# Attention and feed-forward on eight cores: projection jobs reordered, V scratch by head group, weights kept in bf16 in device memory

## The chip, the cores and the metric

The kernel runs on the 8 cores of one Trainium2 chip. Each core has a matrix engine (TensorE, PE in a profile), VectorE (DVE), ScalarE (ACT), GpSimd (POOL), SyncE (SP, which here only issues transfers), and 16 DMA engines. Device memory (HBM) holds inputs, outputs and scratch; SBUF holds tiles of 128 partitions, PSUM the results of matmuls. The metric is the device time of the slowest core in microseconds.

## The reference

```python
xn = layernorm(x)                           # x: 2 x 8192 x 2048
q, k = rope(xn @ Wq + bq, xn @ Wk + bk)     # 16 query heads, 4 key/value heads of 128
v = xn @ Wv + bv
attn = softmax(causal(q @ k.T / sqrt(128))) @ v
gate = (xn @ (Wg - 128).T) * s_gate         # weights are integers 0..255; 5632 hidden units
up = (xn @ (Wu - 128).T) * s_up
ffn = ((silu(gate) * up) @ (Wd - 128).T) * s_down
out = x + attn @ Wo + bo + ffn
```

Each core takes one batch element and a quarter of its query rows (every fourth), 2048 rows; keys and values of all 8192 rows are computed by each core.

## The kernel before

**Stages.** The rows come in 16 chunks of 512 (x tiles of 128 rows, four per chunk). For each x tile VectorE takes the statistics (ln_stats, L743) and normalizes (ln_norm, L754), TensorE transposes it in two halves (job T, L1171), and the halves go to xnT (evicted by VectorE, L860, or ScalarE, L1033). From a chunk come four V jobs (L1182) and four K jobs (L1177) of 16 matmuls each. A V job is evicted into a staging tile vst (two of them) and stored to v_scr. A K job is evicted by ScalarE into kb (L1025); VectorE ropes it (rope_end, L797 to L812), squares it for the norm (L822), and it is stored to kt_scr. A job KN (L1185) sums the squares of a chunk's four heads. Of each chunk POOL copies the core's own 128 rows to xoT.

After four chunks there are 512 own rows: a stage s. Its 16 Q jobs (L1195) take one query weight each, 1 MiB of f32 in memory, which POOL's queue loads and casts to bf16 into one of two buffers wqb. QN and CQ give a bound for the softmax. A unit is one head of one stage: pairs of key tiles S (scores, L1104), the exponential on ScalarE (L1011), the causal mask on POOL (L672), and AV (L1124). Keys and values come back through five ring slots (kring, vring). A finished unit is normalized (L836), transposed (AT) and kept. After stage 3's Q jobs the output jobs WO (L1204) follow, with output weights wob cast by POOL's queue in the same way; VectorE adds bias and x (tile xt) and SP stores the sum (acc_scr). The last 16 WO jobs stand behind all attention. Then come gate, up and down (L1073, L1081, L1227), twice 1024 rows, to the end.

**What sets the order.** `job_order()` lists the big jobs with small ones placed inside them: `(13, ("KN", r - 1, 0))` means ahead of matmul 13 of that job. `schedule()` weaves this list with the S and AV pairs by costs and due marks into one sequence, SEQ. Every engine's program walks SEQ in order and waits on semaphores, so an engine that waits holds all that it has behind. SP is such a program as well: x tiles, K and V stores, rings, tables and later stores pass it in SEQ's order. In chunk r the list was V 0 to 3, then K 0 to 3, with KN of chunk r - 1 in the first V; Q jobs of a stage stood behind its fourth chunk.

**The start.** SP loads six x tiles, the identity, mask, biases and scales (nine small transfers) and tables, while POOL's queue loads and casts wv and wk (four pieces each) and the first two query weights.

## Time and profile before

| | |
|---|---|
| three runs | 4143.77, 4607.17, 4812.53 us; median 4607.17 |
| profiled execution | 4150.89 us |
| its slowest core, span | 4149.3 us (cores 4107.5 to 4149.3) |
| TensorE busy | 3866.2 us (93%) |
| ScalarE, VectorE, POOL busy | 1478.0, 1423.8, 386.8 us |
| HBM read, written | 346.40 MB, 65.08 MB |
| DMA packets | 227744, of them 97640 under 512 B |

The span runs from the first instruction to the last of the slowest core. A busy share is an average over stages with different limits, so a stage has to be read by itself: which engine works in it, and which wait ends last. In a row of a group or of the timeline the bracket tells how long the engine sat idle before it, and what ended that. PEclk is the clock granted to TensorE as a share of 2.4 GHz; it is 1.0 at that level and 0.5 at 1.2 GHz.

### The profile page before, as it was taken

The page shows a single profiled execution, that of the slowest core. Times are in us where ns is not written, and L with a number is a line of the kernel's source. Part 1 is how long each engine was busy: PE and PEld are TensorE (multiplying, and loading weights), DVE is VectorE, ACT ScalarE, POOL GpSimd, SP SyncE. Part 2 cuts the span into 40 slices and gives each one's busy share as a digit, 9 for nine tenths or more (in the row PEclk, how much of TensorE's full clock was granted, in tenths as well). Part 3 has the DMA queues.
Part 4 walks back from the last instruction along what each step waited for, and adds up shares of the span by engine and source line. Part 5 has one row for each costly group of instructions (what it writes and reads, how often), then busy time and mean ns, then how long its engine had stood idle before and what let it go on. Part 6 is the DMA issues. An engine that isn't in the chain of part 4 may idle for free.

```text
span 4149.3 us, 66720 instructions; the slowest of 8 cores (4107.5 to 4149.3 us)
## 1 busy us (share of the span) xinstructions
PE 3866.2 (93%) x25236; PEld 2052.5 (49%) x25236; DVE 1423.8 (34%) x1999; ACT 1478.0 (36%) x1778; POOL 386.8 (9%) x910
## 2 busy tenths in 40 slices
PE   4768878999999998999999999999999999999998
PEld 2334444555566665666665444444444444444443
DVE  5756674555434423211011222222222222222221
ACT  1213335666677777888884000000000001010000
POOL 0002222222211111111111000000000000000000
PEclk8889899999999999999999999999999999999999
DMA  7464345334433145434344411111223211111222
GB/s 180 130 160 96 110 128 98 117 95 132 80 94 100 49 99 121 103 90 108 87 93 97 118 38 40 38 40 46 69 93 105 75 38 39 39 39 45 86 89 81
DMA packets 227744, 361.29 MB, mean 87 GB/s; under 512 B 97640, under 2 KB 134760, under 8 KB 219240
## 3 DMA queue, kind: packets, MB, share of 16 engines
q1 hardware_dynamic: 212456, 302.48, 24.8%
q0 software_dynamic: 14976, 54.53, 8.2%
q8 instruction: 210, 3.44, 0.3%
q14 instruction: 102, 0.84, 0.1%
HBM read 346.40 MB, written 65.08 MB: 99 GB/s over the span
## 4 chain that ended last, share of the span: by engine, by line
PE 82%; DVE 7%; DMA 6%; issue 3%; SPq 1%; ACT 1%; POOL 0%; DVEq 0%; ACTq 0%; POOLq 0%
PE P L1073 15%; PE P L1081 15%; PE P L1227 14%; PE P L1124 11%; PE P L1104 10%; PE P L1182 4%; PE P L1204 4%; PE P L1195 4%; PE P L1177 3%; DMA wqb<-wq_t 3%; DVE stats L743 2%; DMA xt<-x_ownT 2%; DVE rb L799 1%; PE P L1171 1%; DVE t L801 1%
## 5 line engine op out<-in xcount | busy, mean ns | idle before, releaser
L1011 ACT ACTIVATE ptb<-P,ccol 128x1024 bf16<-128x1024 f32 (+7 forms) x1280 | 1220.2, 966 | 565.0 <-PE P L1104 478.2
L1124 PE MATMUL P<-vring,ptb 128*128 128x129 bf16 x8704 | 712.2, 221 | 36.3 <-DVE attb L836 22.4
L1124 PEld LDWEIGHTS P<-vring,ptb 128*128 128x128 bf16 x8704 | 593.8, 98 | 280.1 <-issue 67.7
L1104 PE MATMUL P<-qt,kring 128*128 128x512 bf16 (+7 forms) x2560 | 672.3, 345 | 1.7 <-ACT ptb L1011 1.0
L1053 ACT ACTIVATE fgo<-P,sgs 128x512 f32<-128x512 f32 x176 | 121.3, 689 | 1467.1 <-PE P L1073 1467.1
L1073 PE MATMUL P<-xnf,wgb 128*128 128x512 bf16 x2816 | 622.1, 379 | 3.0 <-DMA xnf<-xo_scr 1.9
L1081 PE MATMUL P<-xnf,wub 128*128 128x512 bf16 x2816 | 622.1, 379 | 0.0
L1227 PE MATMUL P<-gu,wdb 128*128 128x512 bf16 x2816 | 608.1, 379 | 0.0
L1073 PEld LDWEIGHTS P<-xnf,wgb 128*128 128x128 bf16 x2816 | 275.2, 98 | 335.7 <-issue 4.0
L1081 PEld LDWEIGHTS P<-xnf,wub 128*128 128x128 bf16 x2816 | 275.7, 98 | 332.1
L1227 PEld LDWEIGHTS P<-gu,wdb 128*128 128x128 bf16 x2816 | 275.6, 98 | 332.2
L958 DVE SCALAR_TENSOR_TENSOR gu<-P,sus,fgo 128x512 bf16<-128x512 f32 x176 | 132.1, 751 | 869.1 <-PE P L1081 869.1
L1104 PEld LDWEIGHTS P<-qt,kring 128*128 128x128 bf16 x2560 | 247.5, 99 | 259.5 <-issue 20.2
L1195 PE MATMUL P<-xoT,wqb 128*128 128x512 bf16 x1024 | 293.2, 395 | 53.7 <-DMA wqb<-wq_t 50.5
L672 POOL TENSOR_TENSOR ptb<-ptb,maskb 128x128 bf16<-128x128 bf16 x512 | 243.5, 476 | 975.9 <-ACT ptb L1011 974.5
L1204 PE MATMUL P<-feat,wob 128*128 128x512 bf16 x1024 | 295.7, 384 | 15.2 <-DVE ost L937 13.7
L1182 PE MATMUL P<-wvb,xnT 128*128 128x512 bf16 x1024 | 286.3, 395 | 21.5 <-DMA wvb<-wv_t 7.2
L1177 PE MATMUL P<-xnT,wkb 128*128 128x512 bf16 x1024 | 275.7, 385 | 27.9 <-ACT vst L1044 18.9
L937 DVE SCALAR_TENSOR_TENSOR ost<-P,bos,xt 128x512 f32<-128x512 f32 x64 | 48.0, 751 | 435.2 <-PE P L1204 392.7
L773 DVE TENSOR_SCALAR wdb<-wd 128x5632 bf16<-128x5632 uint8 x32 | 99.0, 3093 | 221.9 <-DMA wd<-wd 221.9
L860 DVE COPY xnT<-P 128x1024 bf16<-128x1024 bf16 x112 | 76.8, 686 | 256.1 <-PE P L1171 256.0
L1195 PEld LDWEIGHTS P<-xoT,wqb 128*128 128x128 bf16 x1024 | 90.2, 100 | 125.8 <-issue 84.5
(75 smaller groups left out, 1936.6 us busy)
## 6 DMA issues: line engine op xcount, KB each, us to landing
xb<-x_perm SPq DMA_DIRECT2D x60, 1024.0 KB, 5.8
wqb<-wq_t POOLq DMA_DIRECT2D x64, 512.0 KB, 5.9
wg<-wg SPq DMA_DIRECT2D x88, 256.0 KB, 2.7
wu<-wu SPq DMA_DIRECT2D x88, 256.0 KB, 3.0
wd<-wd SPq DMA_DIRECT2D x32, 704.0 KB, 6.4
vring<-v_scr SPq DMA_DIRECT2D x40, 516.0 KB, 8.0
kring<-kt_scr SPq DMA_DIRECT2D x40, 512.0 KB, 5.3
wob<-wo_t POOLq DMA_DIRECT2D x32, 512.0 KB, 8.9
```

Source lines behind the costliest of these rows:

```text
L672: e.tensor_tensor(out=ptb[i % 4][:, :, 32 * em:32 * em + 64], in0=ptb[i % 4][:, :, 32 * em:32 * em + 64], in1=maskb[:, :, :], op=ALU.mult) ...
L958: e.scalar_tensor_tensor(out=gu[:, ht, tc * 512:(tc + 1) * 512], in0=BK[4 * (n % 2) + 2 + tc], scalar=sus[:, ht:ht + 1], in1=fgo[2 * (n % ...
L1011: e.activation(out=ptb[i % 4][:, :, c0:512], in_=SB[i % 2][:, :, c0:512], func=AF.Exp, scale=EXPS, bias=ccol[:, h:h + 1]).then_inc(s_p, 1)
L1073: gmm = e.matmul(out=BK[b0 + tc], lhsT=wgb[pp][:, dt * 128:(dt + 1) * 128], rhs=xnf[:, dt, tc * 512:(tc + 1) * 512], start=(dt == 0), stop ...
L1081: umm = e.matmul(out=BK[b0 + 2 + tc], lhsT=wub[pp][:, dt * 128:(dt + 1) * 128], rhs=xnf[:, dt, tc * 512:(tc + 1) * 512], start=(dt == 0), ...
L1104: mm = e.matmul(out=SB[i % 2][:, t, c0:512], lhsT=kring[n % NSLOT][:, kt * 128:(kt + 1) * 128], rhs=qt[:, h * 512 + c0:(h + 1) * 512], sta ...
L1124: mm = e.matmul(out=AVQ[:, qi, 0:129], lhsT=ptb[i % 4][:, t, qi * 128:(qi + 1) * 128], rhs=vring[n % NSLOT][:, kt, :], start=(p == 0 and t ...
L1177: mm = e.matmul(out=BK[bank], lhsT=wkb[:, 512 * m + b * 128:512 * m + (b + 1) * 128], rhs=xnT[a % 2][:, m, :], start=first, stop=last)
L1182: mm = e.matmul(out=BK[bank], lhsT=xnT[a % 2][:, m, b * 128:(b + 1) * 128], rhs=wvb[:, 512 * m:512 * (m + 1)], start=first, stop=last)
L1195: mm = e.matmul(out=BK[bank], lhsT=wqb[b % 2][:, m * 128:(m + 1) * 128], rhs=xoT[:, m, :], start=first, stop=last)
L1204: mm = e.matmul(out=BK[bank], lhsT=wob[wb][:, m * 128:(m + 1) * 128], rhs=feat[b][:, m, :], start=first, stop=last)
L1227: dmm = e.matmul(out=BK[2 * (o % 4) + tc], lhsT=wdb[m % 2][:, ht * 128:(ht + 1) * 128], rhs=gu[:, ht, tc * 512:(tc + 1) * 512], start=(ht ...
```

## The change

1. **Order.** In chunks not divisible by four V and K jobs alternate (V 0, K 0, V 1, ...), and KN of the chunk before stands in the first K job. At r = 4, 8, 12 the Q jobs of the stage before move into the chunk: V 0, Q 0, V 1, Q 1, ..., Q 15, then K 0 to 3. POOL's copy to xoT moves from the last V to the last K job.
2. **V scratch.** v_scr is laid out by head group: a V store writes four pieces of 258 bytes per partition (before one of 1032), a ring load reads one run of 4128 bytes per partition (before 16 of 258).
3. **Start.** wv and wk are loaded as f32 by SP into staging tiles wst and cast by ScalarE. Constants come in two transfers (cst, idm). V stores of chunk 0 are issued by POOL. x tile 1 is handled later on VectorE.
4. **Weights.** Stage 0's query weights are cast by POOL's queue as before, and SP stores each back to wq_scr; the next load into the same buffer waits for that store. Stages 1 to 3 load bf16 from wq_scr, on SP. Output weights likewise: 16 cast loads and stores to wo_scr, and 16 plain loads for the last 16 jobs.
5. POOL's memset of a mask tile stands ahead of the wait for the exponential.

```diff
@@ job_order
-        big = [("V", r, t4) for t4 in range(4)] + [("K", r, g) for g in range(4)]
+        vs = [(("V", r, i), []) for i in range(4)]
+        ks = [(("K", r, i), []) for i in range(4)]
...
+        elif r % 4 == 0:
+            s = r // 4 - 1
+            qs = [(("Q", s, h), []) for h in range(16)]
+            big = [x for pair in zip(vs, qs) for x in pair] + qs[4:] + ks
+            for t, (_, inside) in zip(nxt, vs + ks):
+                inside.append((7, t))
+            vs[0][1].append((13, ("KN", r - 1, 0)))
...
         else:
-            for i, t in enumerate(nxt):
-                inside[i].append((7, t))
...
+            big = [x for pair in zip(vs, ks) for x in pair]
+            for t, (_, inside) in zip(nxt, big):
+                inside.append((7, t))
+            ks[0][1].append((13, ("KN", r - 1, 0)))
@@ build_program
-    v_scr = nc.dram_tensor("v_scr", [128, 64, 4, 129], BF16, kind="Internal").ap()
+    v_scr = nc.dram_tensor("v_scr", [4, 128, 64, 129], BF16, kind="Internal").ap()
...
+    wq_scr = nc.dram_tensor("wq_scr", [128, 16, 2048], BF16, kind="Internal").ap()
+    wo_scr = nc.dram_tensor("wo_scr", [128, 16, 2048], BF16, kind="Internal").ap()
...
+        def store_v(e, a, b):
+            job_evicted(e, ("V", a, b))
+            e.dma_start(out=v_scr[:, :, 4 * a + b, :].rearrange("g p c -> p g c"),
+                        in_=vst[b % 2][:, :, :]).then_inc((s_vst if a else s_vst0)[b % 2], 16)
@@ sync_program
+            for i in range(4):
+                load_wkv(i)
+            for j in range(1, 4):
+                load_x(j)
+            load_wkv(4)
+            load_wkv(5)
+            e.dma_start(out=cst[:], in_=cst_in[:, :]).then_inc(s_const, 16)
             e.dma_start(out=ktab[:], in_=ktab_in[0]).then_inc(s_ktab, 16)
+            for i in range(6, 8):
+                e.wait_ge(s_wkv, i - 5)
+                load_wkv(i)
+            load_x(4)
+            load_x(5)
...
+                    if m0 == 0 and kind == "Q" and a == 0:
+                        e.wait_ge(s_wq_ld[b % 2], 16 * (b // 2 + 1))
+                        e.dma_start(out=wq_scr[:, b], in_=wqb[b % 2][:]).then_inc(s_wqst[b % 2], 16)
...
+                    if m1 == JOB_MM[kind] and kind == "Q" and 16 <= 16 * a + b + 2 < 64:
+                        n = 16 * a + b + 2
+                        e.wait_ge(s_wqst[n % 2], 128)
+                        job_done(e, job)
+                        e.dma_start(out=wqb[n % 2][:], in_=wq_scr[:, n % 16]
+                                    ).then_inc(s_wqb_ld[n % 2], 16)
...
-                                in_=v_scr[:, 16 * j:16 * j + 16, g, :]
+                                in_=v_scr[g][:, 16 * j:16 * j + 16, :]
@@ gpsimd_program
-                        if q + 2 < 64:
+                        if q + 2 < 16:
                             job_done(e, it[1])
-                            e.dma_start(out=wqb[q % 2][:], in_=wq[:, (q + 2) % 16]
+                            e.wait_ge(s_wqst[q % 2], 16 * (q // 2 + 1))
+                            e.dma_start(out=wqb[q % 2][:], in_=wq[:, q + 2]
                                         ).then_inc(s_wq_ld[q % 2], 16)
@@ vector_program
+                    if b == 1 and j == 0:
+                        ln_stats(1)
+                        ln_norm(1)
                     if b == 1 and j + 2 < 64:
                         ln_stats(j + 2)
@@ scalar_program
+            def cast_wkv(i):
+                e.wait_ge(s_wst[i % 6], 16 * (i // 6 + 1))
+                dest = wvb if i < 4 else wkb
+                e.activation(out=dest[:, 2048 * (i % 4):2048 * (i % 4 + 1)], in_=wst[i][:],
+                             func=AF.Identity).then_inc(s_wkv, 1)
...
+                        if a == 0 and b >= 2:
+                            cast_wkv(2 * b)
+                            cast_wkv(2 * b + 1)
```

Three places of the order as built. TensorE from the end of chunk 1 into chunk 2, before (L1171 is T, L1177 K, L1182 V, L1185 KN; a name's number tells its buffer):

```order
L1177 MATMUL P<-xnT_46,wkb 128x512 x9
L1182 MATMUL P<-wvb,xnT_45 128x512 x7
L1171 MATMUL P<-ident_bf,xnb_55 128x128 x8
L1182 MATMUL P<-wvb,xnT_45 128x512 x6
L1185 MATMUL P<-sqb_82,onehot 4x512
L1185 MATMUL P<-sqb_83,onehot 4x512
L1185 MATMUL P<-sqb_84,onehot 4x512
L1185 MATMUL P<-sqb_85,onehot 4x512
L1182 MATMUL P<-wvb,xnT_45 128x512 x10
L1171 MATMUL P<-ident_bf,xnb_55 128x128 x8
```

The same place now (L1246 is T, L1252 K, L1257 V, L1260 KN):

```order
L1252 MATMUL P<-xnT_46,wkb 128x512 x9
L1257 MATMUL P<-wvb,xnT_45 128x512 x7
L1246 MATMUL P<-ident_bf,xnb_55 128x128 x8
L1257 MATMUL P<-wvb,xnT_45 128x512 x9
L1252 MATMUL P<-xnT_45,wkb 128x512 x7
L1246 MATMUL P<-ident_bf,xnb_55 128x128 x8
L1252 MATMUL P<-xnT_45,wkb 128x512 x6
L1260 MATMUL P<-sqb_82,onehot 4x512
L1260 MATMUL P<-sqb_83,onehot 4x512
L1260 MATMUL P<-sqb_84,onehot 4x512
L1260 MATMUL P<-sqb_85,onehot 4x512
L1252 MATMUL P<-xnT_45,wkb 128x512 x3
```

KN stood 13 matmuls behind the last K of its chunk, and stands 29 behind it now.

SP at the start, before, from x tiles 6 and 7 to the first V stores:

```order
L505 DMA xb_47<-x_perm 128x2048
L505 DMA xb_48<-x_perm 128x2048
L507 DMA bvs<-bv_t 128x4
L508 DMA sgs<-sg_t 128x44
L509 DMA sus<-su_t 128x44
L510 DMA sds<-sd_t 128x16
L511 DMA bos<-bo_t 128x16
L512 DMA qtab_s<-qtab 128x1024
L544 DMA v_scr<-vst_78 128x516
```

SP at the start now, from the third piece of wv to x tile 4 (xe_115):

```order
L525 DMA wst_120<-wv_t 128x2048
L525 DMA wst_121<-wv_t 128x2048
L529 DMA xb_48<-x_perm 128x2048
L529 DMA xe_113<-x_perm 128x2048
L529 DMA xe_114<-x_perm 128x2048
L525 DMA wst_122<-wk_t 128x2048
L525 DMA wst_123<-wk_t 128x2048
L538 DMA cst_s<-cst 128x148
L539 DMA ktab_s<-ktab 128x1024
L525 DMA wst_124<-wk_t 128x2048
L525 DMA wst_125<-wk_t 128x2048
L529 DMA xe_115<-x_perm 128x2048
```

The V stores of chunk 0 and the small constants left this queue; x tile 4, once fifth, stands behind all eight weight pieces.

SP behind chunk 3, before, from the fourth ring pair on:

```order
L599 DMA kring_60<-kt_scr 128x2048
L602 DMA vring_65<-v_scr 128x16x129
L599 DMA kring_61<-kt_scr 128x2048
L602 DMA vring_66<-v_scr 128x16x129
L550 DMA xo_scr<-xoT 128x16x512
L571 DMA ft_scr<-fstg_74 128x512
L571 DMA ft_scr<-fstg_75 128x512
L562 DMA qtab_s<-qtab 128x1024
L519 DMA xb_48<-x_perm 128x2048
```

And now:

```order
L654 DMA kring_60<-kt_scr 128x2048
L657 DMA vring_65<-v_scr 128x2064
L654 DMA kring_61<-kt_scr 128x2048
L657 DMA vring_66<-v_scr 128x2064
L555 DMA xb_48<-x_perm 128x2048
L603 DMA xo_scr<-xoT 128x16x512
L473 DMA v_scr<-vst_78 128x4x129
L561 DMA wq_scr<-wqb_53 128x2048
L473 DMA v_scr<-vst_79 128x4x129
L561 DMA wq_scr<-wqb_54 128x2048
```

The stores of the first query weights stand behind the rings, an x tile and xo_scr.

## Rows read from the trace of the kernel before

**Rows 1.** Stretches: length, busy of PE, PEld, DVE, ACT, POOL; clock, DMA share, GB/s

```profile
0.00:130.00 130.00, 69.93 (x398) 34.17 (x399) 72.10 (x119) 25.32 (x49) 9.82 (x18) 0.84 0.67 174
130.00:240.00 110.00, 82.09 (x460) 38.65 (x458) 84.08 (x130) 22.50 (x43) 4.08 (x2) 0.91 0.40 126
240.00:330.00 90.00, 61.41 (x313) 27.52 (x314) 45.87 (x77) 20.50 (x32) 16.82 (x38) 0.85 0.75 156
330.00:740.00 410.00, 340.23 (x2477) 190.48 (x2475) 251.51 (x416) 164.08 (x246) 99.75 (x233) 0.93 0.44 111
740.00:1700.00 960.00, 898.99 (x8006) 566.39 (x8004) 420.18 (x693) 680.36 (x793) 181.60 (x420) 0.99 0.38 95
2260.00:2400.00 140.00, 124.54 (x552) 54.16 (x551) 32.80 (x38) 7.58 (x11) 5.27 (x10) 0.96 0.52 123
```

**Rows 2.** Timeline of the start: start, duration, engine, line, operation, idle before

```profile
67.40 1.09 ACT L1044 ACTIVATE vst<-P 128x512 bf16<-128x512 f32 x2 [21.97 <-DMA v_scr<-vst]
74.27 0.69 ACT L1025 ACTIVATE kb<-P,bks 128x512 f32<-128x512 f32 x1 [0.27 <-PE P L1177]
...
95.60 1.67 PE L1182 MATMUL P<-wvb,xnT 128*128 128x512 bf16 x7
```

**Rows 3.** Timeline of TensorE: the first and the last of four KN

```profile
108.76 1.87 PE L1185 MATMUL P<-sqb,onehot 128*4 128x512 bf16 x4 [9.76 <-DVE sqb L822]
...
244.96 1.87 PE L1185 MATMUL P<-sqb,onehot 128*4 128x512 bf16 x4 [6.71 <-DVE sqb L822]
```

**Rows 4.** Q stage: end of chunk 3, first scores (timeline); a weight load (chain)

```profile
231.51 2.11 PE L1177 MATMUL P<-xnT,wkb 128*128 128x512 bf16 x9
...
264.64 10.24 DMA wqb<-wq_t
...
285.57 0.97 PE L1104 MATMUL P<-qt,kring 128*128 128x512 bf16 x4
```

**Rows 5.** Waits of TensorE from 330 to 740: total us, times, longest

```profile
PE P L1195 <- DMA wqb<-wq_t: 14.7, 8, 3.4
PE P L1185 <- DVE sqb L822: 10.2, 4, 3.7
...
PE P L1185 <- DVE fstg L928: 7.0, 2, 4.1
```

**Rows 6.** Waits of TensorE from 740 to 1700

```profile
PE P L1185 <- DVE sqb L822: 16.0, 7, 4.0
PE P L1195 <- DMA wqb<-wq_t: 13.7, 7, 4.1
```

**Rows 7.** Timeline of TensorE in the last output jobs

```profile
2282.66 5.30 PE L1204 MATMUL P<-feat,wob 128*128 128x512 bf16 x16 [4.84 <-DVE ost L937]
```

**Rows 8.** Stretches: transfers at the start, and plain ones in chunk 2

```profile
55.00:60.00 5.00, 0.00 (x0) 0.00 (x0) 0.00 (x0) 0.00 (x0) 0.00 (x0) 0.50 1.00 278
...
155.00:160.00 5.00, 5.00 (x13) 1.42 (x11) 3.68 (x8) 0.60 (x1) 0.00 (x0) 0.51 0.95 325
```

**Rows 9.** Timeline of VectorE: eviction, square after a rope, statistics

```profile
125.91 0.69 DVE L860 COPY xnT<-P 128x1024 bf16<-128x1024 bf16 x1 [3.10 <-PE P L1171]
...
128.64 0.69 DVE L797 TENSOR_TENSOR rb<-kb,ktab_s 64x512 f32<-64x512 f32 x1 [0.78 <-ACT kb L1025]
...
131.65 0.42 DVE L822 TENSOR_TENSOR sqb<-ktst 128x512 bf16<-128x512 bf16 x1
...
157.17 2.45 DVE L743 BATCH_NORM_STATS2 stats<-xb 128x6 f32<-128x512 f32 x4
```

**Rows 10.** Transfers: queue, operation, count, KB each, median us to landing

```profile
wqb<-wq_t POOLq DMA_DIRECT2D x64, 512.0 KB, 5.9
...
vring<-v_scr SPq DMA_DIRECT2D x40, 516.0 KB, 8.0
kring<-kt_scr SPq DMA_DIRECT2D x40, 512.0 KB, 5.3
...
xo_scr<-xoT SPq DMA_DIRECT2D x4, 2048.0 KB, 17.2
```

More of the change, by code:

```diff
@@ L70, in job_order @@
+        jobs += big
+    qs = [(("Q", 3, h), []) for h in range(16)]
+    qs[0][1].append((12, ("KN", 15, 0)))
+    qs[1][1].append((8, ("CK", 3, 0)))
+    for g in range(3):
+        qs[4 * g + 4][1].append((12, ("QN", 3, g)))
+        qs[4 * g + 5][1].append((8, ("CQ", 3, g)))
+    jobs += qs
     for o in range(16):
@@ L416, in build_program @@
         s_vst = [sem(f"v_st{i}") for i in range(2)]
+        s_vst0 = [sem(f"v_st_first{i}") for i in range(2)]
         s_xost = sem("own_st")
```

223 lines of the change are left out of this document (112 added, 111 removed).

## The prediction

> **What bounds the kernel now.** First the stretches of the span [rows 1]: the reader is to see that TensorE is the bound from about 1700 us on, and that what it loses lies ahead of that. It idles 60.1 us of the first 130, 27.9 of the next 110, 28.6 of the next 90, 69.8 of the 410 up to 740, and 61.0 of the 960 after that; the granted clock is 0.84 to 0.93 up to 740, 0.99 or more later, but for 2260 to 2400, where TensorE idles 15.5 us. Only a change that shortens these stalls shortens the span. Then what ends the stalls, stretch by stretch:
>
> - At the start ScalarE can't evict the third V job of chunk 0 until 67.40 us, since its staging buffer's store to v_scr has not landed (wait 21.97); so the first K job is evicted at 74.27 and chunk 1 begins at 95.60 [rows 2].
> - In chunks 1 to 3 every KN (the norm of K) stands in the first V job of the next chunk and waits for VectorE, which ropes K jobs in a burst: four KN waits, 9.76 the first, 6.71 the last [rows 3].
> - In the Q stage the wait is for query weights [rows 4]; between 330 and 1700 it is those weights again, and KN and QN behind VectorE [rows 5, 6]; in the last output jobs it is VectorE, late because of its x tile [rows 7].
>
> The time is made against the profiled execution, 4150.89 us (span 4149.3). That is 0.2% over the lowest of the three runs and 9.9% under their median of 4607.17; the forecast is for an execution like the profiled one. About 2%, 83 us, is what a measurement of this kernel can tell from no change.
>
> **The change, part by part.**
>
> *Start: 10 us gained (4 to 11).* The eight pieces of wv and wk now come as f32 on SP's queue and are cast by ScalarE; V stores of chunk 0 leave that queue; five small constant loads go. The long pole is x tile 4: VectorE's statistics of it stand ahead of the eviction of T(3,0), which V jobs 2 and 3 need. Ahead of it on SP, itself included, stand 1 + 0.1 + 4 + 3 + 2 + 0.6 + 2 + 1 = 13.7 MiB. Plain loads reached 325 GB/s, 3.2 us per MiB [rows 8], so it lands at 2 + 44 = 46; at the 278 GB/s of the mixed start [rows 8] at 54. Statistics (2.7) and eviction (0.7) [rows 9] make 50; the rest of V 2, and V 3, 56. ScalarE casts 512 columns in 0.55 (two evictions took 1.09 [rows 2]), so 2048 in at most 2.2; the last four casts, two behind each eviction, end at 62, and the first K job is evicted at about 63.5, not 74.27. At the slower rate 4 us are left. I take 10, near the plain rate, as nearly all of this traffic is plain.
>
> *Chunks 1 to 3: 18 us (0 to 32).* A cycle is (244.96 - 108.76) / 3 = 45.4 us [rows 3]. VectorE worked 84.08 of 110 us there [rows 1], 34.7 per cycle, TensorE 33.9. V and K now alternate and KN stands 16 matmuls later. Per V/K pair VectorE has eviction, norm, rope and square (125.91 to 132.07, less a 0.78 wait: 5.4) and statistics (2.45 + 0.3) [rows 9]: 8.2, spread evenly instead of heaped on the K half. The cycle lies between 34.7 and 45.4; with the waits from engine to engine left in I take 39.4, nearer the floor because the four KN waits (6.7 to 9.8) are what the move takes away.
>
> *Q stage: 2 us (-18 to 25).* From the end of chunk 3 (233.62) to the first score matmul (285.57) 52 us pass [rows 4]. Now chunk 4's four V jobs are done in it, work of 16 us that was done later (64 matmuls at the 0.23 of nine in 2.11 [rows 4] are 15, and four T). But the store of query weight 0 to wq_scr, which load 2 now waits for, is behind five ring pairs, an x tile and xo_scr on SP's queue. Counted from the end of chunk 3: 2 to the transposes behind which the last rope stands, its 6.2 [rows 9] and 2 for its store; then, at 3.2 us per MiB, rings 16.6 (5.1 MiB), x 3.2, xo 6.5, the store 1.7, and 2 until it counts: 40. Load 2 (median 5.9 [rows 10]) makes 46, while TensorE has run out of V and Q jobs at about 25. Q 2, V 3, Q 3, Q 4 and half of Q 5 with QN and CQ make 66. So 52 - 66 + 16 = 2. With xo at its median of 17.2 [rows 10] and the load at 10.24 [rows 4] it is -18; with no wait for stores, 43 us, it is 25.
>
> *330 to 740: 30 us (10 to 50).* Query weights 14.7, KN/QN 10.2 + 7.0 [rows 5]. In the second half Q jobs alternate with V jobs, and their weights come plain in bf16, half of the bytes read: I take 10. KN's later place takes 12. The clock, 0.93 of 410 us [rows 1], loses 29 us; with the shorter stalls I take 8 back. K 0 to 3 of chunk 4 still follow each other, so not all goes.
>
> *740 to 1700: 22 us (8 to 35).* Query weights 13.7 and KN/QN on VectorE 16.0 [rows 6]: 12 and 10 of them. A stalled chain that is freed here meets ScalarE's exponentials next.
>
> *The last output jobs: 10 us (2 to 14).* One load of 512 KB was read as 1 MiB per 3.5 us job, beside 256 KB of x and 256 KB out; now half. Of 15.5 us idle [rows 1], waits like the 4.84 [rows 7], 10 go. TensorE's gate and up jobs then start earlier.
>
> *Costed at nothing.* The 32 stores of weights (512 KB) run beside matmuls, with a DMA share of 0.38 from 740 on [rows 1], and 64 later loads read half as much; without that cover a store costs what a transfer of its size takes, 5.3 [rows 10]. ScalarE's 16 us of casts lie in the start's chain above. SP waits for a finished Q or WO job before it issues a load; behind it are stores and x tiles of later jobs, three tiles ahead. The mask's memset ahead of its wait is POOL's, which waits for ScalarE anyway. V loads by head group are one run of 4128 bytes per partition instead of 16 of 258: a vring load lands in 8.0, a kring load of the same size in 5.3 [rows 10], and no score waits for a ring. V's stores pay for it, in pieces of 258 bytes: a rival, below.
>
> Sum: 10 + 18 + 2 + 30 + 22 + 10 = 92; 4150.9 - 92 = **4059 us**. The terms' half widths (4, 9, 16, 15, 12, 5) added as squares give 27; 8 times in 10 this case lies in 4025 to 4095.
>
> **Rivals.**
>
> *The store chain decides (0.18).* Every query load 2 to 15 waits for a store that waits for a load. For it: the queue above, and a load of 10.24 while SP's queue is full. Against it: after the rings the queue is light. The Q stage is at -18, and ten more Q jobs lose 2 each: 92 - 20 - 20 = 52, **4099**.
>
> *V's small pieces hold up the start (0.10).* A V store is now 512 pieces of 258 bytes, not 128 of 1032. In the crowded start the old stores took from 50.7 to 67.4; if the time goes by pieces, four times the 16.7 us is 67, from 34 to 101, and the K job that needs that bank waits 45: 92 - 45 = 47, **4104**. Against it: 2048 such pieces cost a vring load only 2.7 us more [rows 10]. The Trainium skill (DMA: Bandwidth & Descriptors, Specifications) says that below 512 B the DMA engine does a read-modify-write, which speaks for this rival; no run so far shows a store of such pieces. By that rule the later V stores too would last longer; two buffers, 16 us apart, hide that.
>
> *VectorE and the weights both leave the path (0.16).* Of the 131 us idle from 330 to 1700 three quarters go, 98 in place of 52: **4013**. For it: the chain of waits there is made of the two things that are moved. Against it: evictions behind statistics stay.
>
> *Slower (0.04).* SP becomes the serial resource: the store is added to each load's period, seven periods of two jobs. At xo_scr's 17.2 [rows 10] that is 7 x 17.2 = 120, against 92 gained: **4179**. It decides from 92 / 7 = 13 us per store on. Against it: xo_scr is four times as large.
>
> **How the numbers follow.** The forecast has 0.52. The range 3995 to 4115 takes in its own range, the third rival with 20 us about it, and most of the first two; the slower case and the ends of the others, about 0.15, stay out. Under 4068 (2%) lie 0.62 of the forecast's case, the third rival and a tenth of the first: 0.50. Over 4234 lies half of the slower rival and what I have not seen: 0.03. Within: 0.47.
>
> **What would show it.** First K eviction at 60 to 68 us and no 22 us wait for v_scr; KN starts 37 to 42 us apart in chunks 1 to 3, their waits under 3; a gap of about 20 us on TensorE ahead of Q 2, then the first score 60 to 72 us after chunk 3; query-weight waits from 600 to 1700 near nothing; idle from 2260 to 2400 near 5. A V eviction of chunk 0 that waits for its store, query weights with longer waits in Q 6 to 15, or KN cycles still at 45 would make it wrong.

## The result, and the profile after

The changed kernel takes 4100.34 us in its profiled execution (before: 4150.89). The ratio of its times to those of the kernel before is 0.9888, 95% interval 0.9846 to 0.9931: 1.1% shorter, which is inside the 2% that a measurement can tell from no change. (The medians over all runs, 4588.88 and, with a fourth run of the kernel before, 4378.09, hold executions in which the cores of one die ran at a lower clock; the ratios, the times of the slowest core and the row "f32 weights" below leave those executions or cores out.) The forecast was 4059, its range 3995 to 4115; the gain is 51 us where 92 were forecast.

Where the 51 us come from, on the slowest core of either profile (start times of TensorE's matmuls from the trace; the last column is the prediction's term):

| stretch | before | after | gained | forecast |
|---|---|---|---|---|
| to the first KN | 108.8 | 108.5 | 0.3 | 10 |
| first to fourth KN (chunks 1 to 3) | 136.2 | 115.4 | 20.8 | 18 |
| fourth KN to first score, less the 16 us of V work moved in | 40.6 | 88.4 | -31.8 | 2 |
| first score to last Q matmul, 16 us of V work moved out | 1427.6 | 1377.6 | 34.0 | 30 + 22 |
| last Q to last WO matmul | 611.2 | 590.6 | 20.6 | 10 |
| last WO to last matmul of all | 1812.8 | 1814.6 | -1.8 | 0 |
| last matmul to the end | 12.2 | 3.7 | 8.5 | 0 |

The gains sum to 50.6; the 16 us are the prediction's estimate. The stretches after, in the columns of [rows 1]:

```profile
0.00:130.00 130.00, 72.25 (x415) 35.58 (x424) 79.13 (x131) 41.55 (x58) 9.67 (x14) 0.92 0.71 204
130.00:240.00 110.00, 87.00 (x489) 41.40 (x497) 90.25 (x141) 22.17 (x44) 4.36 (x2) 0.97 0.59 166
240.00:330.00 90.00, 45.58 (x218) 20.18 (x222) 31.78 (x52) 11.14 (x19) 8.81 (x20) 0.76 0.77 170
330.00:740.00 410.00, 342.97 (x2513) 194.06 (x2562) 263.85 (x435) 169.57 (x259) 97.95 (x233) 0.96 0.45 121
740.00:1700.00 960.00, 897.54 (x8009) 576.28 (x8159) 418.68 (x685) 699.16 (x811) 164.76 (x399) 0.98 0.33 96
2260.00:2400.00 140.00, 138.31 (x632) 62.88 (x644) 39.11 (x43) 12.09 (x18) 0.00 (x0) 1.00 0.26 81
```

Read against [rows 1]: from 240 to 330 TensorE now idles 44 us (before 29) at a clock of 0.76 (0.85), and from 2260 to 2400 1.7 (15.5). From 740 to 1700 it idles about as much as before: 52 to 56 us on the six cores whose matmul records are complete, 52 to 61 before (the row's 62.5 is of a core with some 150 records missing). Something has taken the place of most of what went.

**The start.** Timeline after, ScalarE, VectorE and TensorE, answering [rows 2]; and the stretches around x tile 4 (the last is one of the Q stage, for below):

```profile
55.25 2.47 DVE L794 BATCH_NORM_STATS2 stats<-xe 128x6 f32<-128x512 f32 x4 [14.66 <-DMA xe<-x_perm]
...
58.78 1.01 PE L1246 MATMUL P<-ident_bf,xnb 128*128 128x128 bf16 x8 [14.33 <-DVE xnT L910]
...
67.19 3.71 ACT L1043 ACTIVATE wkb<-wst 128x2048 bf16<-128x2048 f32 x2
...
72.18 0.68 ACT L1085 ACTIVATE kb<-P,cst_s 128x512 f32<-128x512 f32 x1
```

```profile
40.00:45.00 5.00, 4.28 (x26) 1.70 (x23) 0.59 (x1) 1.62 (x2) 0.76 (x1) 1.00 1.08 318
45.00:50.00 5.00, 0.00 (x0) 0.00 (x0) 0.00 (x0) 0.00 (x0) 0.00 (x0) 0.85 0.91 256
50.00:55.00 5.00, 0.00 (x0) 0.00 (x0) 0.00 (x0) 0.00 (x0) 0.00 (x0) 0.50 1.04 121
...
255.00:260.00 5.00, 0.00 (x0) 0.00 (x0) 0.00 (x0) 0.00 (x0) 0.00 (x0) 0.50 1.16 90
```

The 22 us wait for a V store is gone, as forecast. But x tile 4 landed at 55.25 and not at 46: up to 45 us transfers ran at the forecast rate, then the DMA share stayed near 1.0 while 256 and 121 GB/s moved, just when the V stores of chunk 0 were under way (POOL issues the second at 42.87). By 55 us 14.8 MiB had moved, so the loads behind x tile 4 took a share of these rates.

**Chunks 1 to 3.** The first and the last of the four KN, answering [rows 3]; they start 37.8, 39.4 and 38.2 us apart, with VectorE busy 100.9 of 115.4 us. Their four waits are now 0, 1.38, 2.08 and 4.79, where the prediction had under 3 for each:

```profile
108.47 1.02 PE L1260 MATMUL P<-sqb,onehot 128*4 128x512 bf16 x4
...
223.87 1.86 PE L1260 MATMUL P<-sqb,onehot 128*4 128x512 bf16 x4 [4.79 <-DVE sqb L872]
```

**The Q stage.** Timeline of SP's queue (SPq: the second number is how long the issue took), POOL and TensorE, answering [rows 4]:

```profile
232.48 0.89 SPq L603 DMA_DIRECT2D xo_scr<-xoT  x1
233.46 17.04 SPq L473 DMA_DIRECT2D v_scr<-vst  x1
250.60 1.17 SPq L561 DMA_DIRECT2D wq_scr<-wqb  x1
...
269.52 0.53 POOL L750 DMA_DIRECT2D wqb<-wq_t  x1 [94.21 <-DMA wq_scr<-wqb]
...
276.80 3.57 PE L1270 MATMUL P<-xoT,wqb 128*128 128x512 bf16 x8 [26.98 <-DMA wqb<-wq_t]
...
298.94 0.53 POOL L750 DMA_DIRECT2D wqb<-wq_t  x1 [15.54 <-DMA wq_scr<-wqb]
...
312.27 0.97 PE L1170 MATMUL P<-qt,kring 128*128 128x512 bf16 x4
```

SP's issue of one V store, behind ring loads and xo_scr, took 17 us (0.41 for the same store at 206.11, with little ahead of it); the store of query weight 0 is issued behind it at 250.60 and counts at 269.5. Load 2 could start only then, and a later load waited 15.54 for its store again. What lay ahead of it shows in the landings: the last ring at 248.0, the x tile at 250.6, xo_scr at 263.9, the V store at 264.6, the weight's store at 269.0. Meanwhile the DMA engines were busy, but from 255 to 260 they moved 90 GB/s.

**From 330 on.** Waits of TensorE, from 330 to 740 and then from 740 to 1700, answering [rows 5, 6]:

```profile
PE P L1260 <- DVE sqb L872: 7.9, 2, 4.5
PE P L1270 <- DMA wqb<-wq_t: 7.7, 4, 2.7
...
PE P L1252 <- DVE xnT L910: 6.5, 6, 2.3
PE P L1246 <- DVE vst L935: 6.3, 3, 2.7
```

```profile
PE P L1270 <- DMA wqb<-wq_scr: 15.0, 1, 15.0
...
PE P L1260 <- DVE sqb L872: 7.4, 3, 2.9
```

For sqb, KN and QN wait 7.9 us up to 740 (before 10.2) and 7.4 from there on (before 16.0). For bf16 weights there is a single wait, of 15.0 us. In the last output jobs the waits for ost, 13.7 us before (one is [rows 7]), are gone.

**The end.** Each engine closes its program with a DRAIN. POOL's, of the kernel before and of the changed one (duration in ns, then its start):

```profile
L382 POOLq DRAIN  x1: 8554/8554/8554, 4140.5 to 4140.5; - x1
```

```profile
L384 POOLq DRAIN  x1: 3485/3485/3485, 2209.6 to 2209.6; - x1
```

Before, POOL waited for the last output stores ahead of it, so its 8.55 us stood at the very end. The change takes those two waits away (SP keeps its own). The prediction overlooked that edit.

### The profile page after: what moved, and what is told of

Read it like the earlier page. It is cut to its first block, busy times and chain, and to the rows that moved or that the text cites. A ratio compares the mean times of both kernels' runs of the same rounds, so it can differ in the third digit from the quotient of the medians.

```text
span 4098.8 us, 66763 instructions; the slowest of 8 cores (4081.3 to 4098.8 us)
## 1 busy us (share of the span) xinstructions
PE 3817.4 (93%) x24755; PEld 2048.9 (50%) x25236; DVE 1427.2 (35%) x1999; ACT 1486.9 (36%) x1786; POOL 346.5 (8%) x842
## 4 chain that ended last, share of the span: by engine, by line
PE 82%; DVE 8%; DMA 4%; issue 4%; SPq 1%; ACT 1%; POOL 0%; DVEq 0%; ACTq 0%; POOLq 0%
PE P L1139 15%; PE P L1147 15%; PE P L1302 14%; PE P L1190 11%; PE P L1170 10%; PE P L1279 5%; PE P L1270 4%; PE P L1252 3%; PE P L1257 3%; DVE stats L794 1%; DVE rb L849 1%; DVE t L851 1%; DMA wqb<-wq_t 1%; PE P L1246 1%; DVE ktst L862 1%
## 5 line engine op out<-in xcount | busy, mean ns | idle before, releaser
L1170 PE MATMUL P<-qt,kring 128*128 128x512 bf16 (+7 forms) x2522 | 663.2, 344 | 6.7 <-ACT ptb L1071 0.9
L1119 ACT ACTIVATE fgo<-P,cst_s 128x512 f32<-128x512 f32 x176 | 120.9, 687 | 1449.1 <-PE P L1139 1449.1
L1011 DVE SCALAR_TENSOR_TENSOR gu<-P,cst_s,fgo 128x512 bf16<-128x512 f32 x176 | 132.1, 751 | 870.7 <-PE P L1147 870.7
L1270 PE MATMUL P<-xoT,wqb 128*128 128x512 bf16 x957 | 273.6, 391 | 71.1 <-DMA wqb<-wq_t 47.1
L1252 PE MATMUL P<-xnT,wkb 128*128 128x512 bf16 x959 | 272.4, 388 | 31.8 <-DVE xnT L910 15.9
L1257 PE MATMUL P<-wvb,xnT 128*128 128x512 bf16 x966 | 264.6, 386 | 14.2 <-DVE mk L941 5.4
L1279 PE MATMUL P<-feat,wob 128*128 128x512 bf16 x939 | 268.1, 379 | 4.3 <-DVE feat L981 1.0
L990 DVE SCALAR_TENSOR_TENSOR ost<-P,cst_s,xt 128x512 f32<-128x512 f32 x64 | 48.0, 751 | 412.7 <-PE P L1279 377.8
```

What stands on the lines that cost most here:

```text
L1011: e.scalar_tensor_tensor(out=gu[:, ht, tc * 512:(tc + 1) * 512], in0=BK[4 * (n % 2) + 2 + tc], scalar=sus[:, ht:ht + 1], in1=fgo[2 * (n % ...
L1170: mm = e.matmul(out=SB[i % 2][:, t, c0:512], lhsT=kring[n % NSLOT][:, kt * 128:(kt + 1) * 128], rhs=qt[:, h * 512 + c0:(h + 1) * 512], sta ...
L1252: mm = e.matmul(out=BK[bank], lhsT=wkb[:, 512 * m + b * 128:512 * m + (b + 1) * 128], rhs=xnT[a % 2][:, m, :], start=first, stop=last)
L1257: mm = e.matmul(out=BK[bank], lhsT=xnT[a % 2][:, m, b * 128:(b + 1) * 128], rhs=wvb[:, 512 * m:512 * (m + 1)], start=first, stop=last)
L1270: mm = e.matmul(out=BK[bank], lhsT=wqb[b % 2][:, m * 128:(m + 1) * 128], rhs=xoT[:, m, :], start=first, stop=last)
L1279: mm = e.matmul(out=BK[bank], lhsT=wob[wb][:, m * 128:(m + 1) * 128], rhs=feat[b][:, m, :], start=first, stop=last)
```

## The experiments

Medians over the eight cores, us: start of x tile 4's statistics, first KN, fourth KN, first score, last Q matmul, last WO matmul; the end of the program; and the times of the slowest core, or their ends. The row "f32 weights" is of cores 0 to 3. How much a single profile can differ from another of the same kernel: over the 17 runs of the kernel before that the ratios use, the median core ends between 4130.5 and 4144.9, so a few us in the column "end" say little.

| kernel | x4 | KN 1 | KN 4 | score | last Q | last WO | end | slowest core |
|---|---|---|---|---|---|---|---|---|
| before | 40 | 108.8 | 245.0 | 286.4 | 1708.9 | 2313.7 | 4137.0 | 4143.6 to 4157.2 |
| changed | 54 | 107.4 | 222.9 | 306.0 | 1683.7 | 2273.4 | 4088.6 | 4099.9, 4100.3 |
| V by row | 50 | 103.9 | 219.2 | 301.9 | 1680.4 | 2272.5 | 4090.2 | 4096.5, 4105.7 |
| f32 weights | 54 | 107.6 | 223.1 | 288.9 | 1658.0 | 2245.8 | 4060.6 | 4075.8, 4079.2 |
| x 4, 5 first | 40 | 101.4 | 216.1 | 297.5 | 1677.1 | 2266.7 | 4082.5 | from 4092.1 |
| two stores early | 54 | 107.3 | 222.9 | 297.4 | 1674.8 | 2264.7 | 4080.3 | 4093.5 |
| waits at the end | 54 | 108.1 | 223.1 | 305.0 | 1684.4 | 2273.0 | 4091.4 | 4103.7 |
| write-back in stage 1 | 54 | 107.7 | 223.0 | 292.5 | 1691.1 | 2278.5 | 4092.8 | 4108.6, 4119.6 |
| V and K not mixed | 54 | 106.5 | 246.2 | 327.6 | 1723.3 | 2313.7 | 4128.4 | 4136.2 to 4140.3 |
| WO in f32 | 54 | 107.0 | 222.7 | 304.5 | 1683.1 | 2285.3 | 4100.6 | 4111.0 to 4124.2 |
| three edits | 40 | 101.2 | 217.4 | 281.2 | 1654.9 | 2242.7 | 4058.7 | 4065.2 to 4069.9 |
| Q in a block, f32 | 54 | 107.2 | 220.1 | 263.6 | 1662.0 | 2252.6 | 4067.6 | 4077.3 to 4079.6 |
| three edits, rings late | 40 | 102.3 | 217.2 | 273.5 | 1657.7 | 2244.9 | 4059.7 | 4074.2 to 4089.5 |
| feat late | 54 | 107.6 | 222.7 | 306.0 | 1668.0 | 2258.4 | 4073.7 | 4080.0 to 4084.3 |
| write-back mended | 40 | 100.1 | 218.8 | 287.0 | 1658.9 | 2250.4 | 4069.5 | 4075.5 to 4085.2 |
| before, no waits at the end | 41 | 108.7 | 244.9 | 286.2 | 1701.7 | 2304.1 | 4119.5 | 4134.8 |

**V scratch by row.**

```diff
-    v_scr = nc.dram_tensor("v_scr", [4, 128, 64, 129], BF16, kind="Internal").ap()
+    v_scr = nc.dram_tensor("v_scr", [128, 64, 4, 129], BF16, kind="Internal").ap()
-            e.dma_start(out=v_scr[:, :, 4 * a + b, :].rearrange("g p c -> p g c"),
+            e.dma_start(out=v_scr[:, 4 * a + b],
-                                in_=v_scr[g][:, 16 * j:16 * j + 16, :]
+                                in_=v_scr[:, 16 * j:16 * j + 16, g, :]
```

> The changed kernel with V scratch laid out by row again: a V store writes one run of 1032 bytes per partition, a ring load reads 16 of 258. Nothing else differs. Theory A (the small pieces that a V store writes slow every transfer beside it): x tile 4 lands at 46 to 49 us instead of 55, the first KN starts at 100 to 104 instead of 108.5, and of the 27 us that TensorE waits for query weight 2 at least 10 go, so the first score comes at 290 to 302 instead of 312; the whole is 10 to 25 us shorter than the changed kernel. Theory B (the store of query weights waits its turn behind rings, xo_scr and x on SP's queue, whatever the pieces): x tile 4 at 53 to 57, first score at 307 to 317, the whole within 8 us of the changed kernel.

The start followed theory A in kind, but x tile 4 gained 4 us where 6 to 9 were expected; the same core and stretches:

```profile
45.00:50.00 5.00, 0.00 (x0) 0.00 (x0) 0.00 (x0) 0.00 (x0) 0.00 (x0) 0.85 1.03 320
50.00:55.00 5.00, 1.01 (x8) 0.99 (x10) 4.31 (x7) 0.59 (x3) 0.00 (x0) 0.50 0.94 305
...
255.00:260.00 5.00, 0.00 (x0) 0.00 (x0) 0.00 (x0) 0.00 (x0) 0.00 (x0) 0.50 1.11 272
```

With V stored in pieces of 1032 bytes 320 and 305 GB/s moved where it was 256 and 121. The rates agree with the Trainium skill (DMA: Bandwidth & Descriptors, Specifications), which says that the DMA engine reads, modifies and writes below 512 B; that it does so here no run shows. Slowed were not the V stores alone but what ran beside them: the 8 KB packets of x took 1167 ns on average from 50 to 55 us in the changed kernel, 404 with V by row. In the Q stage the same trade bought nothing: 272 and 265 GB/s moved from 255 to 265 us, against 90 and 187, but from 240 to 250, with ring loads now in pieces of 258 bytes under way, 223 and 179, against 301 and 397. By the median of the cores the last ring landed 39.1 us after chunk 3 (32.3 in the changed kernel) and xo_scr 6.7 behind the x tile (11.8); load 2 was issued at 263.9, against 265.0, and fourth KN to first score is 82.7 us, against 83.1. The price only moved from xo_scr to the rings. Theory A falls there, and the 4 us of the start are not there at the end.

**Query weights in f32 throughout** (the stores to wq_scr and the loads from it are taken out, POOL loads all):

```diff
-                        if q + 2 < 16:
+                        if q + 2 < 64:
                             job_done(e, it[1])
-                            e.wait_ge(s_wqst[q % 2], 16 * (q // 2 + 1))
-                            e.dma_start(out=wqb[q % 2][:], in_=wq[:, q + 2]
+                            e.dma_start(out=wqb[q % 2][:], in_=wq[:, (q + 2) % 16]
```

> The changed kernel without the write-back of query weights: all 64 are loaded as f32 and cast by POOL's queue, as before the change; no store, no wait for one. Theory B (stage 0's loads pay for the store ahead of them on SP's queue): load 2 is issued at about 229 us, as soon as Q 0 is done, TensorE has query weight 2 at 240 to 250, and the first score comes at 276 to 292 instead of 312; of that gain later stages give back what bf16 loads brought there (17 us between 600 and 740, some 10 later), so the whole lies within 12 us of the changed kernel. Theory A (slow transfers beside V's small pieces): load 2 is issued at 229 as well but takes over 20 us to land; first score at 298 to 312.

Theory B held for the first score (289), but the gain was not given back: the end is 28 us earlier by the four cores of the profile, 21 to 25 by the median cores of two other runs, 23 by the slowest core's times (ratio to before 0.9827, 0.9799 to 0.9856; the changed kernel's is 0.9888). The write-back of query weights is a loss. And what stood behind it shows, in TensorE's waits from 214 to 300 (core 1) and on SP's queue:

```profile
PE P L1243 <- DVE vst L924: 18.6, 1, 18.6
...
PE P L1256 <- DMA wqb<-wq_t: 3.1, 1, 3.1
```

```profile
233.99 25.89 SPq L473 DMA_DIRECT2D v_scr<-vst  x2
```

TensorE now waits for the eviction of a V job, whose staging tile waits for its store: the issue of the two on SP takes 26 us.

**x tiles 4 and 5 ahead of wk.**

```diff
-            for j in range(1, 4):
+            for j in range(1, 6):
                 load_x(j)
             load_wkv(4)
...
-            load_x(4)
-            load_x(5)
```

> The changed kernel with x tiles 4 and 5 loaded ahead of all pieces of wk; they stand behind 9 MiB instead of 13.7. If x tile 4 is the long pole of the start: its statistics begin before 40 us instead of 55.25, the third V job does not wait, first KN at 96 to 103 us instead of 108.5, and the whole is 6 to 12 us shorter. Rival (wk's pieces, which now come 2 MiB later, are the pole as soon as x tile 4 is early): the first K job ends no sooner than at 70 us, first KN at 105 to 109, the whole unchanged.

As the theory said: statistics at 40, first K eviction at 63.4 (median; the prediction's 63.5), first KN 6 us earlier. At the end it is 6 in this profile, but about 3 over the seven runs of this kernel (the median core ends between 4082.5 and 4093.8), not clear of noise. ScalarE then waits 2.4 for a piece of wk (1.2 to 4.6 on the other cores): the rival is close behind.

**The first two stores early.**

```diff
+                    if m0 == 0 and kind == "K" and a == 1 and b < 2:
+                        e.wait_ge(s_wq_ld[b], 16)
+                        e.dma_start(out=wq_scr[:, b], in_=wqb[b][:]).then_inc(s_wqst[b], 16)
-                    if m0 == 0 and kind == "Q" and a == 0:
+                    if m0 == 0 and kind == "Q" and a == 0 and b >= 2:
```

> The changed kernel with the stores of query weights 0 and 1 to wq_scr issued during chunk 1 (both are loaded by 90 us), so that loads 2 and 3 wait only for Q 0 and Q 1. Stores 2 to 15 stay. Theory B (queue order): POOL issues load 2 at about 229 us instead of 269.5, TensorE's wait of 27 us ahead of Q 2 falls to 5 to 14, and the first score comes at 290 to 300 instead of 312, as loads 4 to 15 still wait for a store each; the whole is 10 to 22 us shorter. Theory A: load 2 is issued at 229 but lands after 250, first score at 302 to 312.

The first score is in theory B's range (8.6 us sooner), the end (8.3) short of it. POOL issues load 2 at 233.39, and the next bound is again the V store; the waits from 214 to 330:

```profile
PE P L1259 <- DVE vst L937: 19.2, 1, 19.2
PE P L1272 <- DMA wqb<-wq_t: 16.0, 4, 9.6
```

**The end.** The waits put back into the changed kernel, and taken from the kernel before:

```diff
+            e.wait_ge(s_out[0], 512)
+            e.wait_ge(s_out[1], 512)
```

> The changed kernel with the two waits for the last output stores put back at the end of POOL's program, where they stood before. Theory: POOL closes its program with a step of 8.6 us that can't begin until those waits are over; without them it is done long before the end. So from the start of the last matmul to the end of the program it takes 12.1 to 12.4 us on every core, as before the change, instead of 3.6 to 3.7; the whole is 8 to 9 us longer and nothing else moves. Rival (the end is set by SP's wait for the last store alone): 3.6 to 3.7 as now.

> The kernel before, with the two waits for the last output stores taken from the end of POOL's program (SP keeps its own). Theory (the end of the kernel before is set by POOL's closing step of 8.55 us, which begins only after those waits): from the start of the last matmul to the end 3.6 to 3.8 us on every core instead of 12.1 to 12.4, the whole 8.5 us shorter and nothing else moved. Rival (only 3 us of it hang on the waits, the amount that putting them back into the changed kernel cost): 9 to 9.5 us.

Put back, they cost 3.0 us, where the theory had 8 to 9 (last matmul to the end 6.6 to 6.7 instead of 3.6 to 3.7 on most cores); taken from the kernel before they give 8.4 to 8.6 on every core, as its theory said (3.6 to 4.3 instead of 12.2 to 12.6). POOL's DRAIN in the one and in the other:

```profile
L384 POOLq DRAIN  x1: 3004/3004/3004, 4098.9 to 4098.9; - x1
```

```profile
L382 POOLq DRAIN  x1: 13696/13696/13696, 2299.6 to 2299.6; - x1
```

So the 8.5 us of the table are the two waits. What they hold back is a DRAIN of 8.55 us in a program with 104 transfers issued by POOL, 3.0 in one with 36; that its length follows their number is argued only. The other 9 us of the median core by which the last kernel is shorter lie where nothing was changed; runs of one kernel differ by as much.

**V and K not mixed.**

```diff
-            big = [x for pair in zip(vs, ks) for x in pair]
+            big = vs + ks
...
-            ks[0][1].append((13, ("KN", r - 1, 0)))
+            vs[0][1].append((13, ("KN", r - 1, 0)))
```

> The changed kernel with the order of chunks not divisible by four as it was before: V 0 to 3, then K 0 to 3, KN of the chunk before in the first V job. Theory (the order gave the 18 us of chunks 1 to 3): KN's starts 44 to 46 us apart instead of 38 to 39.5, KN waits of 6 to 9 us, the fourth KN at 240 to 245 instead of 223; the first score 17 to 22 us later than 306 (median core). In later chunks the KN waits come back, so that the whole is 20 to 40 us longer than the changed kernel. Rival (the cycle is VectorE's work, and V scratch or the stores of V shortened it): 38 to 41 us apart, the whole within 10.

The theory, at its upper end: 40 us. The first and last KN, 46.6 us apart on average:

```profile
107.32 1.86 PE L1260 MATMUL P<-sqb,onehot 128*4 128x512 bf16 x4 [9.76 <-DVE sqb L872]
...
246.99 1.87 PE L1260 MATMUL P<-sqb,onehot 128*4 128x512 bf16 x4 [8.27 <-DVE sqb L872]
```

22 us are lost by the first score and 18 more up to the last Q job. Between these two KN the clock was granted at 0.90 before and 0.89 here (slowest cores), at 0.95 to 0.99 on the cores of the changed kernel. That is not where the 20 us come from: among the changed kernel's cores the stretch lasts 117.2 us at 0.95, 114.7 at 0.97 and 115.4 at 0.99, while VectorE is busy for 100 to 101 us in all three kernels.

**Output weights in f32** (no wo_scr; POOL loads all 32):

```diff
-                    elif kind == "WO" and b == 2 and a + 2 < 16:
-                        job_done(e, it[1])
-                        e.wait_ge(s_wost[a % 2], 16 * (a // 2 + 1))
-                        load_wo(a + 2)
+                    elif kind == "WO" and b >= 2:
+                        k = WOW_NO[(a, b - 2)] + (2 if a + 2 < 16 and b == 2 else 4)
+                        if k < 32:
+                            job_done(e, it[1])
+                            load_wo(k)
```

> The changed kernel with all 32 loads of output weights as f32, cast by POOL's queue, no store to wo_scr. Theory (the last output jobs gained from plain bf16 loads): from the last AV matmul to the last WO matmul 84 to 92 us on the median core, as before the change (88), instead of 70; the whole 14 to 22 us longer than the changed kernel. Rival (those 18 us come from x tiles or output stores that wait less): 70 to 75, the whole unchanged.

From the last AV to the last WO matmul 81 to 89 us (median 86) instead of 70.3 on all cores; 12 us at the end, a little under the forecast 14 because the kernel reached the last AV 3 us sooner. The wait that comes back is hardly the weights': TensorE waits for VectorE's ost, and VectorE for its x tile (41.5 us; 36.9 before, none in the changed kernel):

```profile
PE P L1271 <- DVE ost L985: 15.3, 5, 3.4
PE P L1271 <- DMA wob<-wo_t: 2.5, 2, 1.3
```

```profile
DVE ost L985 <- DMA xt<-x_ownT: 41.5, 8, 10.3
```

**Write-back in stage 1.**

```diff
-                    if m0 == 0 and kind == "Q" and a == 0:
+                    if m0 == 0 and kind == "Q" and a == 1:
...
-                        if q + 2 < 16:
+                        if q + 2 < 32:
                             job_done(e, it[1])
-                            e.wait_ge(s_wqst[q % 2], 16 * (q // 2 + 1))
+                            if a == 1:
+                                e.wait_ge(s_wqst[b % 2], 16 * (b // 2 + 1))
```

> The changed kernel with the write-back of query weights moved by one stage: stages 0 and 1 load f32, stage 1 stores each weight to wq_scr, stages 2 and 3 load bf16. Theory (the place costs: in stage 0 no attention covers the stores and the DMA engines are full): first score at 288 to 294 us (median core), as without write-back; waits for weights under 8 us in stage 1; the 15 us wait in stage 3 stays, because there SP issues the loads behind two loads of feat of 2 MiB each; the whole 4062 to 4077 on the median core, against 4088.6 with the write-back in stage 0 and 4060 without any. Rival (a load that waits for a store costs wherever it stands): waits for weights of 15 us or more in stage 1, the whole 4080 or more.

The theory fell. The whole lies in the rival's range, but not by the rival's waits of 15 us or more: the first score gained 13.5 us and the last Q job came 7 later than in the changed kernel. From the one to the other core 1 takes 22 us longer. Waits for masks are 9 of it: POOL waits for the store, and behind it in its program stand the masks of the attention pairs, for which TensorE now waits (the first row, 560 to 1720; the changed kernel 11.7 there). Waits for f32 weights are another 9 (18.5, against 9.9), those for bf16 weights 3 less; about 9 us more of busy time on TensorE stay unexplained.

```profile
PE P L1190 <- POOL ptb L721: 20.6, 21, 7.7
...
PE P L1270 <- DMA wqb<-wq_scr: 11.7, 1, 11.7
PE P L1270 <- DMA wqb<-wq_t: 8.5, 5, 5.7
```

**Q jobs in a block, f32 weights.**

```diff
-            big = [x for pair in zip(vs, qs) for x in pair] + qs[4:] + ks
+            big = qs + vs + ks
```

> The changed kernel without the write-back of query weights, and with the 16 Q jobs of stages 0 to 2 in one block behind the fourth chunk, as before the change, the V jobs of the next chunk behind them. To be compared with the kernel without write-back alone (4060 on the median core). Theory (V jobs between Q jobs give the f32 loads time, so that bf16 loads had nothing left to gain): waits for query weights between 560 and 760 rise from 4.6 to 9 to 16 us, those up to the first score from 5 to 18 or more; the whole is 10 to 25 us longer. Rival (the mix is worth nothing, as weights have the same total time to arrive): the whole within 6 us.

The whole is as long as with the mix: the median core ends at 4067.4 and 4067.9, there at 4064.1 and 4067.4, and the slowest core's times differ by 1 us. That is the rival, within what these runs tell. The waits did rise (560 to 780, core 1: 11.4 us, with the mix 4.6), as the theory said, so the mix alone takes up most of what the weights cost there:

```profile
PE P L1256 <- DMA wqb<-wq_t: 11.4, 5, 4.2
```

**Feat later.**

```diff
-                            if s == 3:
-                                for i in range(2):
...
+                        elif kind == "Q" and a == 3 and b == 12:
+                            for i in range(2):
```

In the changed kernel, SP's queue and TensorE at the start of stage 3:

```profile
1497.65 0.37 SPq L603 DMA_DIRECT2D xo_scr<-xoT  x1
1498.17 16.18 SPq L609 DMA_DIRECT2D feat<-ft_scr  x2
1514.50 7.13 SPq L581 DMA_DIRECT2D wqb<-wq_scr  x1
...
1529.21 0.59 PE L1270 MATMUL P<-xoT,wqb 128*128 128x512 bf16 x1 [15.03 <-DMA wqb<-wq_scr]
```

> The changed kernel with the two loads of feat (2 MiB each) issued behind Q 12 of stage 3 instead of behind the KN in its first Q job. Theory (SP is a serial resource there: the bf16 load of query weight 2 of stage 3 stands behind xo_scr and both loads of feat, which alone take 8.4 us to be issued): TensorE's single wait of 15 us for a weight from wq_scr falls to under 3, and the last Q job of stage 3 starts 8 to 14 us earlier than 1683.7 (median core), the whole 8 to 14 us shorter. Rival (the load is late because the DMA engines are full, or what waits next, ScalarE's exponentials or VectorE, takes the time): the wait stays over 6 us, or goes and the last Q job starts within 4 us of 1683.7.

The theory: the wait goes (2.0 in two), the last Q job comes 15.7 us sooner, the end 14.9, a little above what it forecast (ratio to before 0.9841, 0.9813 to 0.987).

```profile
PE P L1270 <- DMA wqb<-wq_scr: 2.0, 2, 1.7
```

**Three versions that put the pieces together.** Their edits are the ones above and these, for V stores and rings:

```diff
-                            if a:
+                            if a % 4:
                                 store_v(e, a, b)
...
-                    if kind == "V" and a == 0:
+                    if kind == "V" and a % 4 == 0:
...
+        elif n:
+            x = SEQ_END[(("Q", 0, 10), ("Q", 0, 15), ("K", 4, 1), ("K", 4, 2))[n - 1]]
```

> Three edits on the changed kernel: query weights as f32 in all stages (no write-back), x tiles 4 and 5 ahead of wk, and V stores of chunks 4, 8 and 12 issued by POOL instead of SP, because without the write-back TensorE waited 18.6 us for the eviction of the second V job of chunk 4, whose staging tile's store stood behind rings and xo_scr on SP's queue. If the queue is what holds that store: no such wait over 6 us, first score at 266 to 282 us on the median core (306 in the changed kernel, 291 without the write-back), slowest core 4035 to 4060. Rival (the 16 DMA engines are full there, whichever queue it stands in): first score at 282 to 292, slowest core 4060 to 4075.

> The kernel with three edits (f32 query weights, x tiles 4 and 5 early, V stores of chunks 4, 8 and 12 on POOL), and two more: of the five ring pairs that are loaded at the end of chunk 3 four wait until Q 10 of stage 0 or later, as only the first is needed by the first four units, and xo_scr of stages 0 to 2 is stored behind Q 12. 6 MiB leave the stretch ahead of the first score. Theory (that stretch is bound by what its 16 DMA engines can move): waits for query weights up to the first score fall from 19 to under 8 us, first score at 264 to 274 us instead of 281, the whole 6 to 14 us shorter than the 4058.7 of the median core. Rival (weights come one at a time, each after its buffer's job, so the load's own latency is the bound): first score at 277 to 283, the whole within 5.

> The changed kernel with its write-back of query weights kept and four places mended together: x tiles 4 and 5 ahead of wk; stores of query weights 0 and 1 during chunk 1; V stores of chunks 4, 8 and 12 on POOL; feat loaded behind Q 12 of stage 3. To be compared with the kernel that has the first and third of these and f32 query weights throughout (first score at 281, the whole 4058.7 on the median core). Theory (the write-back costs by its places on SP's queue alone): first score at 278 to 290, the whole 4050 to 4062, no worse than with f32 weights. Rival (a load that waits for a store, 14 times in a row, costs in itself): first score at 290 to 300, the whole 4064 to 4078.

The three edits make the fastest kernel here, 4065.2 to 4069.9 against 4145.7 and 4149.9 before in the same comparison (1.9% less, too few runs of before for an interval) and 4100 for the changed one. The first score is in the theory's range, the slowest core in the rival's: on that core one wait of 10.4 us for a V eviction is left, where the theory had none over 6. With rings and xo_scr later the first score comes 8 us sooner, as the first theory said, but at the last Q job nothing is left of it: the whole is within 5 us, as its rival said. The mended write-back reaches the first score as its theory said and the end as its rival said: about 8 us behind f32 weights over the runs of both (median cores 4064.5 to 4069.5, against 4056.4 to 4058.7), with 28.2 us of waits for weights up to 330 on its slowest core:

```profile
PE P L1272 <- DMA wqb<-wq_t: 28.2, 6, 19.2
```

## Why the prediction was off

The range held the result; the sum did not.

- **Q stage, 2 us: the step that failed** (measured -31.8; median core -25.7). The prediction priced the queue ahead of the first weight store by its bytes, at 3.2 us per MiB, and counted 40 us from the end of chunk 3 until that store counts; it was 54.9 (214.6 to 269.5). SP issued the store when the count has its turn (36.0 us after chunk 3), but what lay ahead landed late: the last ring at 248.0, not 241.4; xo_scr 13.3 us behind the x tile, not 6.5; from there the weight's store took 5.6 until it counted, not 3.7, behind one of chunk 4's V stores, which this change had moved into the stretch and the count left out. The piece sizes bear on it: the rate fell to 90 GB/s beside stores in pieces of 258 bytes, and with V by row xo_scr took 6.7 us (median) while the rings took longer. How much of the 15 us is theirs stays open, since no run had this stretch free of small pieces. The 17 us that SP spent on one V store are not the price by themselves, since V by row cut that issue to 6 us and load 2 started no earlier. Then the prediction allowed 20 us from Q 2 to the first score where it took 35.5, because the chain of store and load goes on at every weight (8.8 us at Q 4); two stores ahead of the rings brought the first score 8.6 us sooner, no stores at all 17. That was the rival "The store chain decides", which had 0.18 and named 4099: its mechanism is what happened, at 1.8 times its price in the Q stage. That its number fits to 1 us is luck: the Q stage and the start came out 24 us below its terms, the other stretches together 22 above.
- **Query weights in 330 to 740 and 740 to 1700, 10 + 12: half there, half given back.** From the first score to the last Q matmul the kernel with feat late takes 1361.0 us (median core; 1356 to 1366), the one with f32 weights 1369.0 (1359 to 1377): plain bf16 loads bring about 8, no more than cores differ. The mix of V and Q jobs took 7 us of these waits without them (11.4 to 4.6 in stage 1), but little of the time. And moving the loads from POOL's queue to SP's made a new wait of 15 us behind the loads of feat. The prediction looked at what stands behind SP's new waits, but not at what stands ahead of its new loads in stage 3. The write-back of query weights cost 21 to 28 us in all, of which 15 hung on that one place.
- **Start, 10: not gained.** The long pole was named rightly (x tile 4, behind 13.7 MiB), and its landing was right up to 45 us. Then it came 9 us late, of which V's small pieces account for 4 (V by row); the rest is open, and so is what the change's smaller edits (the mask's memset, the constants) do, as none was run alone. The rival on these pieces was right in kind, with the wrong victim: not their own bank, but the loads beside them. With x tile 4 out of their way the first K eviction came at 63.4.
- **Chunks 1 to 3, 18: right** (20.8). The cycle was forecast at 39.4 and came to 38.5; undoing the order alone gave it back, and more in later chunks. VectorE, busy 87% of these chunks, is near its floor. Its clock, 0.90 before and 0.95 to 0.99 after, was not in the working, and the stretch does not follow it from core to core.
- **KN and QN later, 12 + 10: true of KN throughout, of TensorE from 740 on.** Their waits for sqb and fstg fell from 17.2 to 12.0 us between 330 and 740, those for sqb from 16.0 to 7.4 after it [rows 5, 6]. But all of TensorE's waits for VectorE between 330 and 740 sum to 53.8 us, before to 54.4: T jobs now wait for vst (6.3), K jobs for csq and fstg (8.9). From 740 to 1700 they fell from 33.5 to 25.5. The term left out who waits in KN's stead.
- **Last output jobs, 10: under-sized** (20.6, about 16 of it by the experiment). VectorE's x tiles, which the prediction named, came late beside f32 weights and in time beside bf16 ones; all of their waits went, not two thirds.
- **The end, 8.5: overlooked.** Two deleted lines at the end of POOL's program, counted at nothing.
- **The working itself.** Two slips. The Q stage's lower end of -18 does not follow from its own numbers (17.2 for 6.5 and 10.24 for 5.9 make -13), and the store-chain rival was priced with it. The half widths that were added as squares are smaller than half of the terms' own ranges, by which 27 would be about 37. Four signs missed besides those above: the first K eviction at 72.2 (60 to 68 forecast), the gap ahead of Q 2 at 27.0 us (about 20), the first score 97.7 us after chunk 3 (60 to 72), and the wait of 15 us for query weights (near nothing). The KN starts, 38.5 apart, were as forecast.
